# Splitting the softmax maxima with one subtraction and three buffers, under another order of the work

**Profiler page.** How to read it: one execution, slowest core, us unless ns; L and a number is a source line. 1 busy time by engine, 2 the same in 40 slices (tenths; PEclk the granted TensorE clock), 3 DMA queues, 4 the chain that set the end, 5 groups by cost and what they waited for, 6 DMA issues and landing times.

```text
span 369.9 us, 10416 instructions
## 1 busy us (share of the span) xinstructions
PE 359.4 (97%) x3703; PEld 204.8 (55%) x3704; DVE 323.8 (88%) x769; ACT 315.3 (85%) x632; POOL 186.8 (51%) x290
## 2 busy tenths in 40 slices
PE   8999999999999999999999999999999999999996
PEld 3635444446655555655457555565554564557875
DVE  6389999999999799898999999998999999973672
ACT  6304888999999899889999899999899999998874
POOL 5385899953595143771034792216780102023873
PEclk9989999999999999999999999999999999999999
DMA  7810427310015000014000033000041000000001
GB/s 244 224 41 18 119 82 193 102 45 17 6 31 144 3 2 6 2 45 132 4 0 3 3 90 86 4 2 7 1 133 43 2 4 4 2 4 2 1 3 57
DMA packets 17187, 17.64 MB, mean 48 GB/s; under 512 B 2460, under 2 KB 15454, under 8 KB 17120
## 3 DMA queue, kind: packets, MB, share of 16 engines
q1 hardware_dynamic: 15840, 16.19, 15.7%
q10 hardware_dynamic: 1296, 0.79, 0.9%
HBM read 6.62 MB, written 0.52 MB: 19 GB/s over the span
## 4 chain that ended last, share of the span: by engine, by line
PE 43%; POOL 3%; ACT 2%; issue 1%; DVE 1%; POOLq 0%; ACTq 0%
PE pv_ps L849 14%; PE max_ps L662 7%; PE exp_ps L671 7%; PE max_ps L795 4%; PE exp_ps L782 4%; PE exp_ps L717 1%; PE exp_ps L631 1%; POOL rstd L1171 1%; PE max_ps L631 1%; ACT probs L974 1%; PE exp_ps L834 1%; PE max_ps L652 1%; PE max_ps L753 1%; ACT hid L950 1%; PE exp_ps L760 0%
## 5 line engine op out<-in xcount | busy, mean ns | idle before, releaser
L1151 DVE TENSOR_REDUCE mx<-max_ps 128x1 f32<-128x512 f32 x384 | 240.9, 681 | 7.8 <-PE max_ps L662 6.3
L974 ACT ACTIVATE probs<-exp_ps 128x512 f32<-128x512 f32 x384 | 200.2, 604 | 15.9 <-PE exp_ps L671 14.6
L662 PE MATMUL max_ps<-k_stack,q_stack 64*128 64x512 bf16 x384 | 111.3, 384 | 2.6 <-issue 2.0
L849 PE MATMUL pv_ps<-probs,v_ones 128*32 128x256 f32 x1536 | 103.2, 385 | 0.1
L671 PE MATMUL exp_ps<-q_stack,k_stack 64*128 64x256 bf16 x768 | 98.4, 272 | 1.1 <-DMA q_stack<-mrows 1.1
L1170 POOL TENSOR_SCALAR var_eps<-mv 128x2 f32<-128x2 f32 (+2 forms) x33 | 6.4, 193 | 138.2 <-DVE mv L1008 137.2
L849 PEld LDWEIGHTS pv_ps<-probs,v_ones 128*32 128x32 f32 x1536 | 43.0, 109 | 31.9 <-issue 8.8
L671 PEld LDWEIGHTS exp_ps<-q_stack,k_stack 64*128 64x128 bf16 x768 | 41.9, 94 | 29.5 <-ACT probs L974 13.3
L662 PEld LDWEIGHTS max_ps<-k_stack,q_stack 64*128 64x128 bf16 x384 | 31.9, 93 | 46.2 <-DVE mx L1151 27.2
L782 PE MATMUL exp_ps<-hT,w 128*128 128x256 f32 x96 | 26.7, 397 | 0.1
L1171 POOL TENSOR_TENSOR rstd<-var_eps,half 128x2 f32<-128x2 f32 (+2 forms) x33 | 23.5, 713 | 2.7
(11 more groups left out here) (129 smaller groups left out, 480.9 us busy)
## 6 DMA issues: line engine op xcount, KB each, us to landing
k_stack<-parts SPq DMA_DIRECT2D x36, 128.0 KB, 2.7
q_stack<-parts SPq DMA_DIRECT2D x30, 128.0 KB
w<-in_w_dram SPq DMA_DIRECT2D x4, 448.0 KB, 3.7
w<-in_w_dram SPq DMA_DIRECT2D x4, 256.0 KB, 2.9
w<-in_ada_dram SPq DMA_DIRECT2D x1, 896.0 KB, 5.0
w<-in_rows_dram SPq DMA_DIRECT2D x1, 832.0 KB, 6.8
q_stack<-mrows SPq DMA_DIRECT2D x48, 4.0 KB
x<-in_x_dram SPq DMA_DIRECT2D x2, 256.0 KB, 3.4
```

The source lines that it names most:

```text
L662: return pe.matmul(max_bank(n), half(q_stack, b, pair, j)[:, t * P:(t + 1) * P], half(k_stack, b, pair, j), start=True, stop=True)
L849: mm = pe.matmul(pv_ps[32 * j:32 * j + 32, cols_of(g // 2)], v_ones[:, b, kt, 4 * g + j, :], probs[:, (4 * i + j) % RING_P, cols_of(of_two ...
L974: act.activation(probs[:, tile % RING_P, :], exp_bank(e), ACT.Exp, scale=SCORE_SCALE[hc // 2 // NB]).then_inc(exp_read, 1)
L1151: dve.tensor_reduce(mx[:, G % 2, 0, t, j, 1, pair % 2:pair % 2 + 1], max_bank(n), AX_X, ALU.max).then_inc(max_read, 1)
```

**Timings so far.**

| what | before |
|---|---|
| median of 3 runs | 371.65 us (371.48 to 372.47) |
| span of the profiled execution | 369.9 us |
| PE busy | 359.4 us (97%) |
| DVE busy | 323.8 us (88%) |
| ACT busy | 315.3 us (85%) |
| POOL busy | 186.8 us (51%) |
| DVE maxima from PSUM (L1151) | 384, 240.9 us busy |
| ACT exponentials (L974) | 384, 200.2 us busy |

**Computes.**

```python
scores = jnp.einsum('bqhd,bkhd->bhqk', Q, K) / np.sqrt(HEAD_DIM)
attn = jax.nn.softmax(scores, axis=-1)      # subtracts each query's own maximum
attn_out = jnp.einsum('bhqk,bkhd->bqhd', attn, V)
x = x + gate1 * (attn_out @ Wo + bo)
```

**Change tried.** The maxima now lie beside a free slot in one array of three sets (before: two sets of two copies each). The upper 16 bits of a float32 maximum are read in place as its first bf16 part, and one `tensor_tensor` writes maximum minus that part, rounded to bf16, as the second. Before, one `tensor_reduce` wrote the negated maximum in bf16, DVE waited for it, and a second formed the rest. The constant rows of `k_stack` are -1 instead of 1. The wait for the rows of an earlier group is now at the first maximum of a group, three groups back; before it stood at the split, two groups back. The table of letters is another one with the same items. Counted over the whole tables with their items spelled out, both have 330 changes between products on 64 and on 128 rows; between a SPLIT and its ROWS stand 6.3 MAX and EXP items on average before and 5.6 after.

```diff
+MAX_SETS = 3
 ORDER_TEXT = """
-tmnnAmnmmnmSnmRnnmmntEEEEnrySyPmRmEEnEtmnmEEnEntSmEEnmRVmEEnmtEDnnEmSPmEEEnnRPEmDEnAExmnEmPSEmEEnnERPmEEmnEDnEtSPmEEnmDERrPnEEED
...
+tmnnAmnmmnmSnmRnnmmntEEEEnSryEytREmmnPEnEmmtEnEmSEnVEmnnERmtnEmEmDEDSPEnnEEmPnRmEmEEAnEmtESnPEnRmEEnEmrPnEErDnEmPSmmEDEEnPRFExDn
...
-        mx = sb("mx", [P, 2, 2, TH, HALVES, 2, 2])
-        ones_rows = sb("ones_rows", [4, S], BF16)
+        mx = sb("mx", [P, MAX_SETS, TH, HALVES, 2, 2])
+        minus_rows = sb("minus_rows", [4, S], BF16)
...
-                        both_parts = mx[:, G % 2, 1, t].rearrange("p j part a -> p (j part a)").bitcast(BF16)[:, 1::2]
-                        mm = pe.transpose(out[0:8, t * P:(t + 1) * P], both_parts, ident_bf[:, :])
+                        upper_halves = mx[:, G % MAX_SETS, t].rearrange("p j part a -> p (j part a)").bitcast(BF16)[:, 1::2]
+                        mm = pe.transpose(out[0:8, t * P:(t + 1) * P], upper_halves, ident_bf[:, :])
...
-            dve.memset(ones_rows[:, :], 1.0).then_inc(ones_tile_set, 1)
+            dve.memset(minus_rows[:, :], -1.0).then_inc(ones_tile_set, 1)
...
                 if name == "SPLIT":
 
                     G = k
-                    upper = mx[:, G % 2, 1].rearrange("p t j part a -> p (t j) (part a)").bitcast(BF16)[:, :, 1::2]
-                    for j in range(HALVES):
-                        dve.wait_ge(*read_by_dve(("MAX", G // GROUPS, GROUP_BEATS * (G % GROUPS) + GROUP_BEATS - 1, j)))
-                    if G >= 2:
-                        dve.wait_ge(*read_by_act(("ROWS", G - 2, 0, 0)))
-                    settle(dve.tensor_reduce(upper[:, :, 2:4], mx[:, G % 2, 0, :, :, 1].rearrange("p t j a -> p (t j) a").unsqueeze(3), AX_X, ALU.max, negate=True))
-                    dve.tensor_reduce(mx[:, G % 2, 1, :, :, 0].rearrange("p t j a -> p (t j) a"), mx[:, G % 2, :, :, :, 1].rearrange("p both t j a -> p (t j) a both"),
-                                      AX_X, ALU.add, negate=True).then_inc(max_split, 1)
+                    dve.wait_ge(max_read, max(FULL[MAX_USE["MAX", G // GROUPS, GROUP_BEATS * (G % GROUPS) + GROUP_BEATS - 1, j]] for j in range(HALVES)))
+                    words = mx[:, G % MAX_SETS].rearrange("p t j part a -> p (t j) part a")
+                    halves = words.bitcast(BF16)
+                    dve.tensor_tensor(halves[:, :, 1, 1::2], words[:, :, 0], halves[:, :, 0, 1::2], ALU.subtract).then_inc(max_split, 1)
                 elif name == "MAX":
                     hc, m, j = k, h, c
                     G, n = GROUPS * hc + m // GROUP_BEATS, MAX_USE[item]
                     pair, t = max_pair_of(m)
-                    if G >= 2 and m % GROUP_BEATS == 0:
-                        dve.wait_ge(max_split, G - 1)
+                    if G >= MAX_SETS and m % GROUP_BEATS == 0 and n == min(MAX_USE["MAX", hc, m, jj] for jj in range(HALVES)):
+                        dve.wait_ge(*read_by_act(("ROWS", G - MAX_SETS, 0, 0)))
                     dve.wait_ge(max_full, FULL[n])
-                    dve.tensor_reduce(mx[:, G % 2, 0, t, j, 1, pair % 2:pair % 2 + 1], max_bank(n), AX_X, ALU.max).then_inc(max_read, 1)
+                    dve.tensor_reduce(mx[:, G % MAX_SETS, t, j, 0, pair % 2:pair % 2 + 1], max_bank(n), AX_X, ALU.max).then_inc(max_read, 1)
```

More of the change, by code:

```diff
@@ L172 @@
 ORDER_TEXT = """
-tmnnAmnmmnmSnmRnnmmntEEEEnrySyPmRmEEnEtmnmEEnEntSmEEnmRVmEEnmtEDnnEmSPmEEEnnRPEmDEnAExmnEmPSEmEEnnERPmEEmnEDnEtSPmEEnmDERrPnEEED
-mnPOEmEmEEnSPEmEnDmErRPnGEnEEmEPmSEEFnnEPRmEEnmaEnmEEaSnEErEPREaEmEmnEPmEnEEnaEPmEEmEnSaFPnOEmRGaanmbamnabbEEmEEnbamEEnbESmEnaPR
-nmbbabbmsnSbabREnmmbPPEnnmaaaabEmZEnSmEbbbbEEnEEmnPRnEEamnSEPEEmEbEnDDPmEnEEmPRDDnEmDEPSnOEEEmEGnEPmEcDEEnmRccVnmEcEEPmEnEEmcPES
-nEnmccmnSccmnRcmEnEPEEcmnnERPEEEmEnPSmnEcEmEPnEEmRPOFEnEmcGnEmSEcdEnEmEdRPEEdEmndnEPmEnEdcccdmSndddmnddEmZEEnEPEEmndPRmnEEmESdcP
@@ L177 @@
[L177 to L180, removed]
@@ L181 @@
-innEmERPnEEEEmPimnEEnEiPSmEmEEnPORmniGinmiiESnmEiEnRmEmjEEnniEVmnEiEEmPnEEEEmPEnEiSmEnEimSPRmiinmRPnEEEmnPnmEEPSEmEEnnEPRmEEnEmP
-OEEEnmSEGPRnEEmEEmPnEEEmnEPnEmEkjESjEPREEkjEEPkEEEEiEEPiEEjPPjkOijjjkGjlqkkjqqllqkkilkqliqllqljljkkqqjllqqljjkqlkljqkllqkqqijljl
-qqkkjliqkjjljlqklqqkkqkl
+tmnnAmnmmnmSnmRnnmmntEEEEnSryEytREmmnPEnEmmtEnEmSEnVEmnnERmtnEmEmDEDSPEnnEEmPnRmEmEEAnEmtESnPEnRmEEnEmrPnEErDnEmPSmmEDEEnPRFExDn
+nEEmPOEmEmSDEEnPmEnERGmEPEnmEEEnSPrEnEnEmRPmEnEmaEmEEaEnESEnaPRnEmEmEEPnmEEEnaEPEEEmmSnPOannERGmaanmbaambEZEEbEnmbaEnmFEEbEnPmmn
@@ new lines @@
+bbSbanmaSbRbbsmnbPRaPEmmnaaabaEnEnnEbbSbmERbnEEEEmPnmEnDEEPmDmESEEnEPEamnERPbEmEDnmEPDnOEEEEmDGEnEmSPcEnmEDRcPEcEnmcESVmEnEEmPcn
+RnmccmnccSnmEEcmEnERPEEEcnnmPEmEEnEPSnEmEcEmPEmnERPZOEnEmcGSnFEEmcdEmEnERdPEdmEnEdnEPcEmndccdnScmdddnmdEdEEnmEPEEmEnRPdSnmEEEmdP
+RnmnEddddEEEnmDSEPnEmEEmPDREnEmEdEmPEDnnDESEmOVmnEEmDEPDEnRGnEEmPSeEmnERemEEEFnEnPmEEnEEmSPmmeEEEnRPEmEnEEPEnmeEPZEnmEEnPmnOSeEE
+GnEEmRPfnmefSenmfeeEnEmfemmEEnfePfnnmSRfffEnEemfefnmEfEEmPeRenEefmSEEmEnfefnERfEmEEnDEmPEemEEnnSEPnEEmEmPfnEEmDRPEnmEEDnPOfmEDDE
@@ new lines @@
+EEnGEmDnEPSgmEnESRggVEEnmRPmEEnEEnPmEEmnEEPESmEEnmRgPEEnEmEnPgEnmEnEPmEEmESnPmnORgGgnmgnhmghhEEEnEmhggEnPmESgZnEEEPnmRghEEmFnggg
+ghSnmmhhhmEnEhEhnEmERPEnEEhmEnPhEnEmgSmShhhRhRmnhDEEnFEEPnEDEnEmPmEEDnDEEnPmEEEmnPmOEmESEEGmDDnERPiESEEmnmRPnEEEinEEmmEPnSEEEPiR
+mmEnEEPnnEEEEmPiEEEnmniPSEEmnmERPnmiimnSiOimEnEEGiRmmEEnEiVnmEEnEEPinEEEmSmEPinEmEiEnRPnmSijinmmRPEnmEPmEEEnnEPEEESmnnEPREEnmEmP
+OnEEEEmSGPREnEmEmEPEEmEnnEPEmnESEEPkRjEEkEEPEjkEjEEiEEkPjEEPijPOjijjkGjqlkkjqiqllqlkjkkqljqklqqjlklilqllqkjqlkqjlljqllqkkqjqljql
@@ L184 @@
+iqkklqkjijjlqjqkqllkkqkl
 """
@@ L592, in _ @@
                         sp.wait_ge(ones_tile_set, 1)
-                        sp.dma_start(k_stack[MAX_SLOTS, k], ones_rows[:, :].unsqueeze(1).to_broadcast([4, PAIRS, S])).then_inc(ones_set[k], 16)
+                        sp.dma_start(k_stack[MAX_SLOTS, k], minus_rows[:, :].unsqueeze(1).to_broadcast([4, PAIRS, S])).then_inc(ones_set[k], 16)
                     stack(k, 0, c, k_stack, PARTS_K, split_k, SPLIT_K_NO, stacked_k)
@@ L1122, in _ @@
             dve.memset(warm[:, :].bitcast(F32), 0.0).then_inc(first_tile_set, 1)
-            dve.memset(mx[:, :, :, :, :, :, :], 0.0)
+            dve.memset(mx[:, :, :, :, :, :], 0.0)
             dve.memset(half[:, 4:5], 0.0).then_inc(zeros_set, 1)
             dve.memset(half[:, 0:T], -0.5).then_inc(id_ready, 1)
-            dve.memset(ones_rows[:, :], 1.0).then_inc(ones_tile_set, 1)
+            dve.memset(minus_rows[:, :], -1.0).then_inc(ones_tile_set, 1)
             dve.memset(v_ones[:, 0], 0.0).then_inc(v_set[0], 1)
```

**Predicted.** It saw PE, DVE and ACT all nearly full from 30 to 330 us, none alone at its limit. Of 6 to 9.5 us DVE time saved, about 3 us reaches the end: 371.65 - 3 gives 368.6 us, range 364.5 to 372.0.

**After the run.** New time over old: 1.0075, so slower.

The changed kernel takes 373.89 us (median of 20 runs, 373.14 to 377.0) where the kernel before takes 371.36 us (median of 20): a ratio of 1.0075, 95% interval 1.0056 to 1.0094. It is slower by about 2.5 us. The profiled execution's span is 371.7 us, before 369.9 us.

What follows compares the result with a forecast made beforehand.

Steps and rivals of the forecast that it cites:

- the table of letters: Order of work in attention: moves work but not its amount; booked at zero, with an uncertainty of 2 to 3 us.
- The split's saving: 48 splits on DVE: one small instruction fewer in each, 0.13 to 0.2 us apiece, 6 to 9.5 us of DVE's time.
- A third to a half of the saving at the end: Whole kernel: of the 6 to 9.5 us of DVE time saved, this share reaches the end, about 3 us.
- ACT takes over as the limit: Attention stretch: ACT is as full as DVE (27.8 to 28.6 of 30 us), so only part of DVE's saving arrives.
- The third buffer adds little: Wait for rows two groups back: rarely binds, so the extra buffer was expected to bring little.
- DVE's time is on the path, in part: Attention, 30 to 330 us: PE's weight loads waited 27.2 us in 75 places for a DVE maximum to free a bank.
- The way to the other side: New order makes PE or ACT wait: 5 us more against 3 us saved, 373.5 us; chance of slower 0.14.

**Why the prediction was wrong.**

The prediction was 368.6 us, 3 us faster than the kernel before; measured were 373.9 us, 2.5 us slower.

- **Main cause, the table of letters** (the order of work that every engine walks). The prediction booked zero for it, because both tables have the same letters and the same 330 changes between 64 and 128 rows. The new table alone, with the old split, took 375.1 us, 3.9 us more than the kernel before. The step that failed is to judge an order by a count of what PE does in it, and to leave out how it meets the engines that read PE's results. With each maximum taken over 128 instead of 512 scores, so that DVE has slack, the kernel took 368.2 us with the old table and 368.8 us with the new one: the cost fell from 3.9 us to 0.6 us by the medians, 1.0 us by the means. From 40 us to the last maximum DVE was idle for 15.7 us before, 17.3 us with the new table alone and 17.9 us in the changed kernel.
- **The table's cost depends on the split.** With the new split, the old table took 372.9 us and the new one 373.9 us, so there the table costs 1.0 us. Averaged over both splits the table costs about 2.4 us; averaged over both tables the split costs about 0.2 us.
- **How the order does it stays open.** PE has three banks for DVE, and a maximum takes 0.60 us from start to start (three take 1.88 us, the last 0.68 us of it), so DVE has work for at most about 1.8 us after the last product for it (an estimate from these times). The parts of the gaps between two such products that go beyond 2.5 us sum to 3.2 us before, 4.9 us after, 5.8 us with the table alone and 3.3 us with the new split alone, so the long gaps go with the table. But beyond 1.8 us they sum to 20.8, 22.4, 23.2 and 22.3 us, which doesn't part the tables, and with maxima and exponentials shortened both tables have the same long gaps (4.7 and 4.9 us), so they may in part come from the waits themselves. The 128-row stretches of PE are 2 to 3 us longer with the new table; its runs of scores are 4.2 us shorter with maxima and exponentials shortened, and 0.5 us with both whole. No run changed the gaps alone.
- **The split's saving, mis-sized.** The prediction had 6 to 9.5 us less work for DVE, from one subtraction of about 0.15 us in place of a pair that held DVE for 0.28 us. The busy time of the splits fell from 16.2 to 13.2 us, 3.0 us, as the subtraction took 0.276 us on average. The one subtraction reads two SBUF operands, and where a GpSimd instruction was under way it mostly ended only 0.02 to 0.04 us after that one (14 of the 15 that took over 250 ns), and was up to 0.70 us long in the changed kernel and up to 1.16 us with the split alone. By the Trainium skill, page "SBUF — State Buffer", section "Who interferes with whom", a DVE instruction with two SBUF inputs contends with a GpSimd instruction that reads SBUF, and one with at most one SBUF input, outside the modes that use both of DVE's ports, does not; the trace agrees, as the reductions, with one input, took 144 to 177 ns in every kernel, and none of the 39 that began beside a running GpSimd instruction in the kernel before took over 176 ns.
- **A third to a half of the saving at the end: nothing arrived.** With the old table and the new split the kernel took 372.9 us, 0.44% more than before; with the same three sets but two reductions in place of the subtraction 370.6 us, ratio 0.9989 (0.9973 to 1.0006). So the subtraction in place of the two reductions cost 2.3 us there by the medians. A delay of up to 1.16 us comes between two maxima, each of which frees a bank for PE. Under the new table the new scheme as a whole gained 1.2 us over the old split by the medians, at the edge of the noise; the loads of the transposes waited 4.4 us for the split instead of 7.9, which fits. Which part of the scheme gains it there, the subtraction or the third set, wasn't tried.
- **ACT takes over as the limit:** tested only with shortened work. With the maxima alone shortened the kernel took 368.2 us, with the exponentials shortened too 364.3 us. So ACT is worth up to 3.9 us once DVE has slack; the saving that ACT should have capped never came.
- **The third buffer adds little: right.** Its wait ended 0.2 us of idle time, and under the old table three sets with two reductions took the time of before.
- **DVE's time is on the path, in part: right**, and a small part: with only the maxima shortened, 142 us less of DVE's work, the kernel took 368.2 us for 371.4.
- **The way to the other side was named**, with 373.5 us: waits from the new order, 5 us against 3 us saved. It named the right culprit, the order. That its time came out within 0.4 us is partly luck, as its terms were 5 us and 3 us: measured, the order cost 3.9 us and the new split then gave back 1.2 us (or, in the other sequence, the split cost 1.7 us and the order 1.0 us more).

A theory of mine on the table fell on the way: that PE pays for 389 changes of its tile form instead of 361. With maxima and exponentials shortened, which leaves PE's order nearly alone, the new table took 365.2 us and the old one 364.3 us; and with 18 letters moved by one or two places, which brought the count back to 361, the changed kernel took 376.8 us and not 370 to 372.

**What to carry to other kernels.**

Don't book zero for a new order of work because a count on one engine is unchanged: where several engines are busy for over 90% of a stage, two orders that cost PE nearly the same on its own (364.3 and 365.2 us) can differ by 3.9 us once their readers are at full length. Shortening the work of one engine at a time, under either order, shows which reader the order runs into. Before two small instructions are made one, see whether the one has two SBUF inputs and whether GpSimd is busy beside it: in that case the pair can be the cheaper form. A change made of a new instruction and a new schedule has to be taken apart in both directions, as here each part alone cost time (1.7 and 3.9 us) and together they cost less (2.5 us) than their sum.

**What the runs showed of the hardware.**

- A subtraction of 8 elements per partition took 174 ns on average beside an idle GpSimd and up to 1.28 us beside a busy one (in the kernel with 18 letters moved), and those over 250 ns nearly always ended 0.02 to 0.04 us after the GpSimd instruction; with 24 of the changed kernel's 48 beside GpSimd that is (378 - 174) ns x 24 = 4.9 us of standing still. Two reductions in its place, 155 and 174 ns, never stood still.
- After a float32 product of 128x32 tiles (PV, 256 columns) the next weight load began 0.52 us after PV's last at the median in the changed kernel, whether it was for a 64-row score product (70 times) or for a 128x128 product (15 times), and 0.007 us after it where it was for another PV product; leaving 64 rows for 128x32 or 128x128 took 0.31 to 0.32 us at the median. A change between column sizes on 128 rows can thus cost as much as one between 64 and 128 rows. By the Trainium skill, page "TensorEngine Tiling (Array Packing)", section "Key Properties", changing the tiling mode drains TensorE; the 0.52 us on 128 rows agree with it, beside 0.007 us where nothing changed.
- Moving 18 of 1,304 letters by one or two places changed the time by 2.9 us, a little more than the whole change.
